# Attention and feed-forward layer on eight cores: reordered first transfers, a second hardware queue for stores, and layernorm steps tied to the count of key tiles

**Trace summary.** How to read it: one execution, slowest core, us unless ns; L and a number is a source line. 1 busy time by engine, 2 the same in 40 slices (tenths; PEclk the granted TensorE clock), 3 DMA queues, 4 the chain that set the end, 5 groups by cost and what they waited for, 6 DMA issues and landing times.

```text
span 1754.4 us, 32046 instructions; the slowest of 8 cores (1731.6 to 1754.4 us)
## 1 busy us (share of the span) xinstructions
PE 1669.3 (95%) x11008; PEld 795.4 (45%) x11008; DVE 951.2 (54%) x2123; ACT 814.8 (46%) x984; POOL 125.5 (7%) x257
## 2 busy tenths in 40 slices
PE   5999888879999999999999999999999999999998
PEld 2444444434444444444444444444444444444443
DVE  3433446355646565656465656575657565655433
ACT  3444556445535454455445545454455444542111
POOL 2111001000101000100010001000100010001000
PEclk9999999989999999999999999999999999999999
DMA  9899997978982656265626563666256625651531
GB/s 191 175 190 216 201 170 143 196 152 215 235 213 85 205 168 178 88 202 160 186 88 193 168 189 85 185 171 195 88 169 180 198 78 171 167 160 52 157 96 48
DMA packets 212446, 281.02 MB, mean 160 GB/s; under 512 B 48320, under 2 KB 132288, under 8 KB 212288
## 3 DMA queue, kind: packets, MB, share of 16 engines
q1 hardware_dynamic: 199568, 255.91, 51.5%
q0 software_dynamic: 12720, 23.07, 10.4%
HBM read 260.05 MB, written 46.14 MB: 175 GB/s over the span
## 4 chain that ended last, share of the span: by engine, by line
PE 76%; DMA 8%; DVE 7%; ACT 4%; issue 3%; SPq 1%; POOL 1%; DVEq 0%; ACTq 0%; POOLq 0%
PE F L72 55%; PE O L72 13%; PE S L72 7%; DMA vt<-v_d 5%; ACT E L432 1%; DMA xl<-x 1%; DMA wgu<-gu_bf 1%; ACT y L500 1%; DMA wq<-mq 1%; SPq L76 1%; DVE x L507 1%; DVE hT L573 1%; DVE bnB L487 0%; ACT y L251 0%; DVE y L470 0%
## 5 line engine op out<-in xcount | busy, mean ns | idle before, releaser
L72 PE MATMUL F<-x2T,wgu 128*128 128x512 bf16 x3072 | 764.5, 380 | 14.5 <-DVE rsx L440 3.9
L432 ACT ACTIVATE E<-S 128x2048 bf16<-128x2048 f32 x256 | 480.4, 1876 | 542.1 <-PE S L72 542.1
L72 PEld LDWEIGHTS F<-x2T,wgu 128*128 128x128 bf16 x3072 | 260.1, 97 | 359.4 <-issue 157.6
L72 PE MATMUL F<-wd_sb,hT 128*128 128x512 bf16 x1536 | 357.6, 379 | 0.4 <-ACT y L601 0.4
L72 PEld LDWEIGHTS O<-vt,E 128*128 128x128 bf16 x4096 | 271.0, 98 | 147.8 <-issue 37.4
L72 PE MATMUL O<-vt,E 128*128 128x128 bf16 x4096 | 313.4, 220 | 21.0 <-DVE vt L441 19.4
L550 DVE SCALAR_TENSOR_TENSOR th<-th,F 128x512 f32<-128x512 f32 x192 | 131.8, 687 | 347.9 <-ACT th L546 347.8
L441 DVE TENSOR_SCALAR vt<-vt,rsx 128x512 bf16<-128x512 bf16 x512 | 179.3, 351 | 94.8 <-DMA vt<-v_d 49.4
L72 PEld LDWEIGHTS F<-wd_sb,hT 128*128 128x128 bf16 x1536 | 141.6, 98 | 168.2 <-issue 23.6
L72 PE MATMUL S<-qk 64*128 64x512 bf16 x1024 | 158.1, 388 | 5.6 <-ACT E L432 5.3
L546 ACT ACTIVATE th<-F 128x512 f32<-128x512 f32 x192 | 113.4, 591 | 72.8 <-PE F L72 72.7
(11 more groups left out here) (75 smaller groups left out, 886.2 us busy)
## 6 DMA issues: line engine op xcount, KB each, us to landing
wgu<-gu_bf SPq DMA_DIRECT2D x192, 512.0 KB, 4.8
vt<-v_d SPq DMA_DIRECT2D x512, 128.0 KB, 3.0
xl<-x SPq DMA_DIRECT2D x32, 512.0 KB, 10.5
x<-x SPq DMA_DIRECT2D x32, 512.0 KB, 6.2
out<-x SPq DMA_DIRECT2D x31, 512.0 KB, 3.2
gu_bf<-gu POOLq DMA_DIRECT2D x12, 1024.0 KB, 18.7
v_d<-vst SPq DMA_DIRECT2D x16, 512.0 KB, 14.6
qk<-qk_d SPq DMA_DIRECT2D x16, 512.0 KB, 5.8
```

Of the source, the lines that this page charges most:

```text
L72: "tensor", lambda t: t.matmul(out, lhsT, rhs, start=start, stop=stop),
L432: lambda s: s.activation(to, S[:, :], AF.Exp, scale=0.125, accum_out=accx[:, K % 16:K % 16 + 1]),
```

**Starting point.**

| | before |
|---|---|
| time, median of 3 | 1753.07 us (1749.59 to 1753.48) |
| profiled execution, its own time | 1755.92 us |
| its span, slowest core | 1754.4 us |
| PE busy | 1669.3 us, 95% of the span |
| DVE busy | 951.2 us, 54% |
| ACT busy | 814.8 us, 46% |
| DMA packets | 212446, 281.02 MB |
| packets under 2 KB | 132288 |
| SyncE's queue, share of 16 engines | 51.5% |
| GpSimd's queue, share of 16 engines | 10.4% |

**Reference program.**

```python
# x: (16, 2048, 1024); Mq, Mk: (1024, 512); Mv: (1024, 1024); 8 heads of 64
def attn(x, Mq, Mk, Mv):
    q = (x @ Mq).reshape(B, H, C, 64)
    k = (x @ Mk).reshape(B, H, C, 64)
    v = (x @ Mv).reshape(B, H, C, 128)
    scores = einsum('bhqk,bhck->bhqc', q, k)
    att = softmax(scores / 8, axis=queries)
    att4 = att.reshape(B, C, H, C)
    return einsum('bqhc,bhcd->bqhd', att4, v).reshape(B, C, 1024)

def ffn(x, w_gate, w_up, w_down):         # int32 weights, scaled by 1/127
    h = silu(x @ wg.T) * (x @ wu.T)       # hidden 3072
    return h @ wd.T

x = x + layernorm(attn(layernorm(x)))
x = x + layernorm(ffn(layernorm(x)))
```

**Modification.** The first transfers: the weights for k come in two halves, requested right behind those for q, and those for v in two column halves, requested later. The loads of x tiles from tile 4 on wait for the first half of k's weights (before: q's weights), and from tile 8 on they are issued from ScalarE's queue. Normalisation and transposition of tiles 0 to 7 are emitted between the first products. Block 0 makes its four key groups in one loop over the contraction, and block 1 makes q and k in 256-column halves. A small activation runs once at the start.

The stores: q and k go out on ScalarE's queue. The v tiles of two blocks share one staging tile and one store, in runs of 1024 bytes where there were 512. A load of v waits for the one store that it reads.

The conversions are 24 of half the size where there were 12. The two scalings of v by the softmax sum are emitted later, or by the product that needs them. The statistics of the second tile after attention come four side entries behind the first, where a delay of 5.1 in modelled time was.

```diff
-SLOT = 5.1
-    q_w = [P.sem(f"q_w{i}") for i in range(3)]
+    q_w = [P.sem(f"q_w{i}") for i in range(5)]
-    vst = [sb(f"vst{i}", [128, 2048], BF16, ramp) for i in range(4)]
+    vst = [sb(f"vst{i}", [128, 4096], BF16, ramp) for i in range(4)]
+    P.act(lambda a: a.activation(warm[:, :], mhalf[:, 0:1], AF.Identity, bias=mhalf[:, 1:2],
+                                 scale=mhalf[:, 0:1]), const_done)
     def load_x(T, *waits):
-        xl_tok[T] = P.dma("sync", xl[T % 4][:, :],
+        xl_tok[T] = P.dma("sync" if T < 8 else "scalar", xl[T % 4][:, :],
...
-                load_x(T + 4, t, w_tok[0])
+                load_x(T + 4, t, w_tok["k0"])
...
-        if T in (2, 3) or T >= 20 and T % 2:
+        if T in (0, 1, 2, 3, 4, 6) or T >= 20 and T % 2:
...
+        def keys_at_once():
+            ready = [xnT_tok[4 * blk + j] for j in range(4)]
+            four, done = [next_bank(banks) for i in range(4)], []
+            for dt in range(8):
+                for i, (name, ap) in enumerate(four):
+                    first = [bank_free.get(name), *ready, *w_ready[1][:1]] if dt == 0 else \
+                        w_ready[1][1:] if dt == 4 else ()
+                    tok = P.mm(ap, wk[:, 512 * dt + 128 * i:512 * dt + 128 * (i + 1)],
+                               xT[:, 512 * dt:512 * (dt + 1)], dt == 0, dt == 7, first, done=dt == 7)
+                    done.append(tok)
+                P.spent(4 * MM, 0.5)
...
+        def narrow_unit(which, i, g):
+            w, st = (wq, qst[par]) if which == 0 else (wk, kst[par])
+            name, ap = next_bank(banks)
+            for dt in range(8):
+                first = [bank_free.get(name), *w_ready[which],
+                         *(xnT_tok[4 * blk + 2 * g + j] for j in range(2))] if dt == 0 else ()
+                done = P.mm(ap[:, 0:256], w[:, 512 * dt + 128 * i:512 * dt + 128 * (i + 1)],
+                            xT[:, 512 * dt + 256 * g:512 * dt + 256 * (g + 1)], dt == 0, dt == 7, first,
+                            done=dt == 7)
...
+        def qk_store(which, ev=None):
+            def store():
                 qk_stored[blk] = P.dma(
-                    "sync", bass.AP(qk_d.tensor, row, [[2048, 128], [128 * 2048, 2], [1, 1024]]),
+                    "scalar", bass.AP(qk_d.tensor, row, [[2048, 128], [128 * 2048, 2], [1, 1024]]),
...
+            P.later(1.4, store)
...
-            if hh == 1 and c2 == 1:
-                v_stored[blk, half] = P.dma(
-                    "sync", bass.AP(v_d.tensor, (16 * b + half) * 131072 + 256 * k4,
-                                    [[1024, 128], [2 * 131072, 8], [1, 256]]),
-                    bass.AP(st, 0, [[2048, 128], [256, 8], [1, 256]]), q_vs[2 * par + half],
+            if par and hh == 1 and c2 == 1:
+                def store():
+                    v_stored[pair, half] = P.dma(
+                        "scalar" if pair % 2 == 0 else "sync",
+                        bass.AP(v_d.tensor, (16 * b + half) * 131072 + 512 * (pair % 2),
+                                [[1024, 128], [2 * 131072, 8], [1, 512]]),
+                        bass.AP(st, 0, [[4096, 128], [512, 8], [1, 512]]), q_vs[2 * (pair % 2) + half], *ev)
...
     def load_v(K, c):
-        stored = [v_stored[4 * b + 2 + p, h] for p in range(2) for h in range(2)]
         v_tok[K, c] = P.dma("sync", vt[i][:, :], v_d[16 * b + t, :, 512 * c:512 * (c + 1)], q_v[i],
-                            *stored, av_tok[K - 6, c] if K >= 6 else None)
+                            v_stored[2 * b + c, t % 2], av_tok[K - 6, c] if K >= 6 else None)
...
-        P.later(3.6, lambda: v_scale(K, 0))
-        P.later(6.5, lambda: v_scale(K, 1))
+        P.later((9.0, 9.0, 6.5, 3.6)[K % 4], lambda: v_scale(K, 0))
+        P.later((20.0, 15.5, 14.0, 11.0)[K % 4], lambda: v_scale(K, 1))
     def v_scale(K, c):
+        if (K, c) in vs_tok:
+            return
...
     def av_unit(K, c):
+        v_scale(K, c)
...
         if Q % 4 == 3:
-            for d in range(2):
-                P.later(1.5 + SLOT * d, lambda d=d: half_stats(G, c, d))
+            P.later(1.5, lambda: half_stats(G, c, 0))
+            if G == 1:
+                P.later(4.1, lambda: half_stats(G, c, 1))
+            else:
+                hooks[side_at[0] + 4] = lambda: P.later(1.5, lambda: half_stats(G, c, 1))
...
     def convert(c, *waits):
-        conv_tok[2 * c] = conv_tok[2 * c + 1] = P.dma(
-            "gpsimd", bass.AP(gu_bf.tensor, 2 * c * 256 * ROW, [[2 * ROW, 256], [ROW, 2], [1, 1024]]),
-            bass.AP(gu_hbm.tensor, 2 * c * 262144, [[2048, 256], [1024, 2], [1, 1024]]), q_conv[c], *waits)
+        conv_tok[c] = P.dma(
+            "gpsimd", bass.AP(gu_bf.tensor, c * 256 * ROW, [[2 * ROW, 128], [ROW, 2], [1, 1024]]),
+            bass.AP(gu_hbm.tensor, c * 262144, [[2048, 128], [1024, 2], [1, 1024]]), q_conv[c], *waits)
...
-    first = u0[0:8] + u1[0:8] + u0[8:16] + u1[8:16]
+    for unit in u0[0:4]:
+        unit()
+        P.tick(4 * MM)
+    ln1(4)
+    ln1(5)
+    load_w("v0", 3, wv, mv_hbm, 1024, (0, 8), (0, 512))
+    u0[4]()
+    turn(4)
+    turn(5)
+    ln1(6)
+    ln1(7)
+    load_w("v1", 4, wv, mv_hbm, 1024, (0, 8), (512, 512))
+    for unit in u1[0:8]:
+        unit()
+    turn(6)
+    turn(7)
+    for unit in u1[8:16]:
+        unit()
+    first = u0[5::2] + u0[6::2] + u1[16::2] + u1[17::2]
...
-    early_conv = {22: 0, 32: 1, 42: 2, 52: 3}
-    later_conv = {(4, 6): 4, (4, 14): 5, (5, 6): 6, (5, 14): 7, (6, 6): 8, (6, 14): 9, (7, 4): 10, (7, 10): 11}
+    early_conv = {22 + 5 * c: c for c in range(8)}
+    later_conv = {(4 + u // 16, u % 16): 8 + c for c, u in enumerate(4 + 7 * c // 2 for c in range(16))}
```

More of the change, by code:

```diff
@@ L145, in build @@
     q_xl = [P.sem(f"q_xl{i}") for i in range(4)]
-    q_w = [P.sem(f"q_w{i}") for i in range(3)]
+    q_w = [P.sem(f"q_w{i}") for i in range(5)]
     q_qks = [P.sem(f"q_qks{i}") for i in range(NBLK)]
     q_vs = [P.sem(f"q_vs{i}") for i in range(4)]
+    q_x1a = [P.sem(f"q_x1a{i}") for i in range(4)]
     q_qk = [P.sem(f"q_qk{i}") for i in range(2)]
@@ L152, in build @@
     q_x2T = [P.sem(f"q_x2T{i}") for i in range(8)]
-    q_conv = [P.sem(f"q_conv{i}") for i in range(NHT // 2)]
+    q_conv = [P.sem(f"q_conv{i}") for i in range(NHT)]
     q_wgu = [P.sem(f"q_wgu{i}") for i in range(4)]
@@ L160, in build @@
     ident = sb("ident", [128, 128], BF16)
+    warm = sb("warm", [128, 1], F32)
     bnB = sb("bnB", [128, 96], F32)
@@ L316, in build @@
     bank_free = {}
-    qk_stored, v_stored = {}, {}
+    qk_stored, v_stored, v_ev = {}, {}, {}
     wide = [(f"{n}{i}", t[i][:, :]) for n, t in (("O", O), ("F", F)) for i in range(2)]
@@ L327, in proj_units @@
     def proj_units(blk, banks):
-        par = blk % 2
+        par, pair = blk % 2, blk // 2
         xT = xnT[par]
-        qk_ev, v_ev = {}, {}
+        qk_ev = {}
         def group(lhs, rhs, ready):
@@ L343, in qk_unit @@
             w, st = (wq, qst[par]) if which == 0 else (wk, kst[par])
-            ready = [w_tok[which], *(xnT_tok[4 * blk + j] for j in range(4))]
+            ready = [*w_ready[which], *(xnT_tok[4 * blk + j] for j in range(4))]
             name, ap, done = group(lambda dt: w[:, 512 * dt + 128 * i:512 * dt + 128 * (i + 1)],
@@ L350, in qk_unit @@
             if i == 3:
-                ev = [qk_ev[n] for n in range(4)]
-                row = 2 * blk * 128 * 2048 + 1024 * which
+                qk_store(which)
+        def keys_at_once():
[9 more added lines that the diff above has]
+                P.spent(4 * MM, 0.5)
+            for i, (name, ap) in enumerate(four):
+                dst = bass.AP(kst[par], 256 * i, [[2048, 128], [1024, 2], [1, 256]])
+                qk_ev[i] = bank_free[name] = evac(dst, ap, done[28 + i])
+            qk_store(1)
@@ new lines, in narrow_unit @@
+        def narrow_unit(which, i, g):
[7 more added lines that the diff above has]
+                            done=dt == 7)
+            P.spent(4 * MM, 0.5)
+            qk_ev[g, i] = bank_free[name] = evac(
+                st[:, 1024 * g + 256 * i:1024 * g + 256 * (i + 1)], ap[:, 0:256], done)
+            if g and i == 3:
+                qk_store(which, [qk_ev[a, n] for a in range(2) for n in range(4)])
@@ L353, in qk_unit @@
+        def qk_store(which, ev=None):
+            st, ev = (qst, kst)[which][par], ev or [qk_ev[n] for n in range(4)]
+            row = 2 * blk * 128 * 2048 + 1024 * which
+            def store():
                 qk_stored[blk] = P.dma(
-                    "sync", bass.AP(qk_d.tensor, row, [[2048, 128], [128 * 2048, 2], [1, 1024]]),
+                    "scalar", bass.AP(qk_d.tensor, row, [[2048, 128], [128 * 2048, 2], [1, 1024]]),
                     bass.AP(st, 0, [[2048, 128], [1024, 2], [1, 1024]]), q_qks[blk], *ev)
+            P.later(1.4, store)
@@ L357, in v_unit @@
         def v_unit(j, c2):
-            ready = [w_tok[2], xnT_tok[4 * blk + j]]
+            ready = [w_tok[f"v{c2}"], xnT_tok[4 * blk + j]]
```

(84 more changed lines are left out.)

**Effect.** The edit hardly moved the run time (-0.42%).

The changed kernel takes 1740.99 us (median of 5 runs, 1739.37 to 1746.09) where the kernel before took 1749.63 us (median of 5, 1748.87 to 1753.48). The ratio is 0.9958, with a 95% interval of 0.9939 to 0.9977: faster by 0.4%, some 7 us by the ratio and 8.6 us by the medians. The prediction was 1728 us, 25 us less than before. In the experiments some executions were disturbed on one half of the chip; they are left out of every ratio and mean, and one profile that was disturbed on cores 4 to 7 is read on cores 0 to 3 only.

What follows compares the result with a forecast made beforehand. The prediction took TensorE to bound the kernel over most of the span. It summed 9 us at the start and 16 us while projections and attention run together to 25 us off 1753, giving 1728 us, range 1706 to 1748.

Steps and rivals of the forecast that it cites:

- The step that failed: Feed-forward stage: it should keep its time, since the second tile's statistics move little; no gain or loss counted.
- The start: Before the ninth product group, behind x tiles and weights of k and v: about 11 us could be gained, 9 taken.
- The middle stage: Projections with attention, 160 to 350 us: 16 us taken of 39 us of TensorE idle time and missing clock.
- half-sized conversions, stores with half as many descriptors, fewer waits of each load, later scalings: Projections with attention: said to shorten waits through scalings of v; part of the 16 us, no size of its own.
- The rival of the prediction: Scalings just ahead of products stall TensorE 0.2 us in each of 128: 26 us, about 1770 us; slower had chance 0.07.

**Why the sum was wrong: the stage that was put at nothing.**

**Main cause.** The prediction added 9 us at the start and 16 us in the stage of projections with attention, nothing in the feed-forward stage, and came to 25 us off; the measured gain is 7 to 9 us. In the profiled executions the change gained 22 us up to the first tanh, where the feed-forward stage starts, and lost 10.5 us from there to the last tanh, because it emitted the layernorm steps of the second tile at another place. With only that place put back to a delay of 6.6 in modelled time, the kernel took 0.9877 of the time before (0.9844 to 0.9910), where the full change took 0.9958 (0.9939 to 0.9977), and the stretch from the first to the last tanh fell from 1328.8 to 1315.9 us (medians of eight cores; 1318.3 before the change).

**The step that failed.** The prediction said that the feed-forward stage should keep its time, since the second tile's statistics move little. They do move little, in two ways by turns. In every other group of tiles the second tile's scaling on ScalarE came 8.19 us behind the first's, where it was 7.58 us. In the groups between them it came sooner, 4.59 us behind where it was 5.45. ScalarE after the change, in a group of the second kind:

```profile
778.32 1.52 ACT L564 ACTIVATE y<-y,nbB,rsB 128x512 f32<-128x512 f32 x2 [0.53 <-POOL nbB L252]
...
782.91 1.52 ACT L564 ACTIVATE y<-y,nbB,rsB 128x512 f32<-128x512 f32 x2
```

and before:

```profile
799.39 1.52 ACT L500 ACTIVATE y<-y,nbB,rsB 128x512 f32<-128x512 f32 x2 [0.80 <-POOL nbB L247]
...
804.84 1.52 ACT L500 ACTIVATE y<-y,nbB,rsB 128x512 f32<-128x512 f32 x2 [1.20 <-POOL nbB L247]
```

What counts is what stands behind the moved steps. Where the scaling comes later, the next exponential comes later with it, and TensorE waits 1.7 us for it. Where it comes sooner, the residual additions that follow it fall between two feed-forward steps of VectorE, `th` (the gate's part of a hidden tile) and `hT` (the finished hidden tile), and TensorE waits for the bank of its output memory that `hT` frees. VectorE on the slowest core after the change:

```profile
783.20 0.68 DVE L614 SCALAR_TENSOR_TENSOR th<-th,F 128x512 f32<-128x512 f32 x1
783.89 1.33 DVE L571 TENSOR_TENSOR x<-x,y 128x512 f32<-128x512 f32 x2
785.14 0.68 DVE L536 COPY y<-O 128x512 f32<-128x512 f32 x1
785.74 0.68 DVE L234 BATCH_NORM_STATS2 bnB<-x 128x6 f32<-128x512 f32 x1
...
787.54 0.69 DVE L637 TENSOR_TENSOR hT<-th,F 128x512 bf16<-128x512 f32 x1
```

and TensorE's next operation that needed the bank:

```profile
788.38 1.02 PE L71 MATMUL F<-x2T,wgu 128*128 128x512 bf16 x4 [1.36 <-DVE hT L637]
```

At the like place before the change, the evacuation and the statistics stood between the two steps as well, but the residual additions came behind `hT`:

```profile
803.75 0.69 DVE L550 SCALAR_TENSOR_TENSOR th<-th,F 128x512 f32<-128x512 f32 x1 [0.28 <-ACT th L546]
...
807.01 0.69 DVE L573 TENSOR_TENSOR hT<-th,F 128x512 bf16<-128x512 f32 x1
...
808.22 1.29 DVE L507 TENSOR_TENSOR x<-x,y 128x512 f32<-128x512 f32 x2
```

So `hT` starts 4.34 us behind `th`, where it was 3.26, and 3.00 with the place put back. The two waits come by turns on the slowest core: for `hT` 7 times and for the exponential 6 times. On core 3 they sum to 10.0 and 10.1 us, with 0.3 us put down to `rsx`, a reciprocal on VectorE, mostly for the same bank; before the change the exponential had 5.2 us and `rsx` 3.9. That is 11.3 us more, about the size of the loss. With the place put back (its slowest core) the waits for `hT` were gone, those put down to `rsx` were 2.0 us and those for the exponential 4.8. TensorE, busy 95% of the span, has no slack for such waits. With the scalings of v emitted early again and the new layernorm place kept, the stretch was still 1326.0 us; with both put back it was 1318.0.

**The start, 9 us predicted.** Right in kind, 7.6 us in size: the first product with v's weights came at 54.9 us where it came at 62.5 us. The prediction priced the 64 early products at the full rate, 13.8 us; in the kernel before they took some 18 us on the slowest core, since the first eight behind a wait took 3.3 to 3.6 us where eight later ones take 1.73.

**The middle stage, 16 us predicted.** The profiled executions show 15.0 us from the first v product to the first tanh. The timed runs say less: the 7.3 us of the whole, with the 10.5 lost later added and the 7.6 of the start taken off, leave about 10 us, an estimate. So the term was some 6 us too large, its nearness to 15.0 is in part luck, and most of its reasons were not borne out. Its basis was a little wide too: 8.8 of the 19.4 us of waits for scaled v tiles came in one wait at 356 us, behind the 160 to 350 us that were priced. The prediction named half-sized conversions, stores with half as many descriptors, fewer waits of each load, and later scalings.
- Later scalings: not the cause. With the scalings early again, and all else as changed, the first tanh came at 349.4 us, and at 353.2 us in the full change.
- Wider stores: no effect that shows. In two kernels that differ in them, beside whole conversions, the mean over the cores was 1723.8 and 1724.1 us; in another pair, with half-sized ones, the ratio was 0.9904 wide and 0.9912 per block. The Trainium skill, page "DMA: Bandwidth & Descriptors", section "Specifications", gives 512 bytes as the least transfer for the line rate. Stores in runs of 512 bytes already stand there, and these two pairs agree with it.
- Half-sized conversions: probably a gain, but not by themselves. With whole ones in the full change the ratio was 0.9995, so no gain was left that shows, and the mean of the cores was 9.1 us longer. In a kernel with the new start, on one queue, whole ones cost 5.6 to 7.3 us of the mean. Both differences are between runs of different occasions, and the intervals of the ratios do not part them. Put alone on the kernel before, the halves gave 1.0003.
- The new start with its order and the fewer waits of each v load, with whole conversions, stores per block and one queue, made 10.5 to 12.3 us by the mean of the cores, so 3 to 5 us beyond the 7.6 of the start. Which of its parts made those is not shown, nor why halves gain only beside it.

**The second queue** was given no price of its own, and it has none that shows. In the kernel with the layernorm steps and the scalings of v in their old order, the ratio was 0.9897 with all its transfers on SyncE and 0.9904 with two queues, although SyncE then waited 15.1 us for normalised x tiles between 160 and 350 us. The Trainium skill, page "DMA: Bandwidth & Descriptors", section "Issuing engines are not separate DMA queues", says that transfers started by several engines end up on the same 16 DMA engines, and that a second issuer saves only the time to issue. This run agrees: the time stays, and so does the DMA share (0.95 and 0.88 from 160 to 250 and 250 to 350 us on the slowest core, 0.96 and 0.85 with two queues).

**The rival of the prediction**, a scaling emitted just ahead of its products that holds TensorE in each group of four key tiles, at 26 us, did not occur. With the scalings late and the layernorm delay back, the feed-forward stretch was 1315.9 us, less than before the change, and TensorE's waits for scaled v tiles in it were 2.1 us on the slowest core.

**Size of the whole.** 7.6 and 15.0 less 10.5 is 12 us, and the timed runs say 7 by the ratio. The profiled execution of the kernel before was a long one of its kind (mean of its cores' spans 1743.8 us; 1736 to 1741 on the chips of the experiments), so a single profile overstates the gain of the middle stage by some microseconds.

**What to carry to other kernels.**

In a stage where TensorE is busy nearly all the time, a reordering of short steps on other engines has to be priced by what stands behind each moved step in its engine's stream; shifts of 0.6 to 0.9 us in one tile's steps cost 0.8% here. When a change has many parts, undo the one that looks harmless: with it undone, this change was nearly three times as good. Take the stage from the trace but the size from timed runs, since stretches of single profiled executions differed by up to 8.6 us where the times did not.

**What the runs showed of the hardware beyond what was expected.**

ScalarE and VectorE kept the order of their streams even when a later instruction was ready. ScalarE was idle for 5.07 us before a scaling of 1.52 us (694.10 us) while an exponential stood behind it whose scores had been finished since 689.74 us. VectorE ran the last steps of a tile's statistics to 787.5 us although the product that `hT` reads had ended at about 786.6. Moving 27.27 MB from SyncE's queue to ScalarE's changed the time by nothing that shows (0.9904 against 0.9897). Halving the conversions from 1 MB to 512 KB brought 9.1 us of the mean of the cores in one kernel, 5.6 to 7.3 in another and 1.3 in a third, so the size of these background transfers had no fixed price; on what it depends is not shown.
